# Four half banks for two attention passes, and extra matmuls that nobody reads

### What is the reference?

```python
# attention, on layernorm(x)
qkv = x @ w_attn                                   # 128 query features, 8 key, 8 value
att = einsum('bhqd,bkd->bhqk', q, k) / sqrt(8)     # causal, softmax over k
x = x + einsum('bhqk,bkd->bhqd', softmax(att), v) @ w_proj
# expert layer, on rmsnorm(layernorm(x)) * gamma
sim = einsum('pbnhd,hkpd->pbnhk', q, keys)         # 8 heads, 32 keys on each of two sides
scores, pk = top_k(top_k(sim[0], 16) + top_k(sim[1], 16), 16)
h = gelu(einsum('bnd,bnhkd->bnhk', xn, down[idx])) * softmax(scores)
x = x + einsum('bnhk,bnhkd->bnd', h, up[idx])
```

### Which lines change?

The two passes use four pieces of 512 columns, two in `score[2]` and two in `score[1]`, so step u waits for ScalarE's reading of step u-4. The second set of transposes (`acc_transposes(.., 1)`, which writes `score[1]`) now waits until ScalarE has read the whole pass ahead of it. A new function `keep_busy` issues matmuls of a 128x128 identity with 256 columns of `sel` into memory that nobody reads: 40 and 16 in the prologue, 2 after each of the first six steps of the second pass, and 4 after each of the last four pair tiles of a turn.

```diff
--- before.py
+++ after.py
@@ -32,6 +32,7 @@
 PAIRS = sum(na * nb for _, na, nb in PAIR_BLOCKS)
 BANK = 512
 MAX_STEPS = 12
+ATT_BANKS = 4
 BUFS = 3
 
 
@@ -162,7 +163,7 @@
 
 
         score = [ctx.enter_context(nc.psum_tensor(f"score{n}", [P, EXPERTS], FP32)) for n in range(BUFS)]
-        att = [score[2][:, n * BANK:(n + 1) * BANK] for n in range(2)]
+        att = [score[2 - n // 2][:, (n % 2) * BANK:(n % 2 + 1) * BANK] for n in range(ATT_BANKS)]
         misc = [ctx.enter_context(nc.psum_tensor(f"misc{n}", [P, BANK], FP32)) for n in range(2)]
 
 
@@ -533,10 +534,10 @@
                     eng.wait_ge(max_step, at(max_step, b, 0))
                 if u < 4:
                     dst = halves[0][:, 4 * u:4 * u + 4, 0, :]
-                    src = att[u % 2][:, :].rearrange("p (h k) -> p h k", h=4)
+                    src = att[u % ATT_BANKS][:, :].rearrange("p (h k) -> p h k", h=4)
                 else:
                     dst = late_scores[:, 2 * (u - 4):2 * (u - 3), :].rearrange("p h k -> p (h k)")
-                    src = att[u % 2][:, :]
+                    src = att[u % ATT_BANKS][:, :]
                 eng.activation(dst, src, ACT.Copy).then_inc(max_kept, 1)
 
             def max_back(b):
@@ -554,7 +555,7 @@
                     dst = probs0[:, 2 * u:2 * u + 2, :].rearrange("p h t -> p (h t)")
                 else:
                     dst = probs1[:, 4 * (u - 8):4 * (u - 7), :].rearrange("p h t -> p (h t)")
-                eng.activation(dst, att[u % 2][:, :], ACT.Exp, scale=float(HD) ** -0.5).then_inc(att_probs, 1)
+                eng.activation(dst, att[u % ATT_BANKS][:, :], ACT.Exp, scale=float(HD) ** -0.5).then_inc(att_probs, 1)
 
             def age_x2(b):
 
@@ -1062,12 +1063,12 @@
             def scores_for_max(b, u):
 
                 if u == 0:
-                    if later(b):
-                        eng.wait_ge(att_probs, at(att_probs, b, 0))
                     eng.wait_ge(ahead_in, every(ahead_in, b))
-                elif u > 1:
-                    eng.wait_ge(max_kept, at(max_kept, b, u - 1))
-                bank = att[u % 2]
+                if u >= ATT_BANKS:
+                    eng.wait_ge(max_kept, at(max_kept, b, u - ATT_BANKS + 1))
+                elif later(b):
+                    eng.wait_ge(att_probs, at(att_probs, b - 1, MAX_STEPS - ATT_BANKS + u + 1))
+                bank = att[u % ATT_BANKS]
                 nh, nk, h0, j = (4, P, 4 * u, 0) if u < 4 else (2, T, 2 * (u - 4), 1)
                 for n in range(nh):
                     eng.matmul(bank[:, n * nk:(n + 1) * nk], q_ahead[:, h0 + n, j * P:(j + 1) * P],
@@ -1093,9 +1094,9 @@
                         eng.wait_ge(max_kept, every(max_kept, b))
                     else:
                         eng.wait_ge(prob_masked, at(prob_masked, b - 2, TILES * FH - 1))
-                elif u > 1:
-                    eng.wait_ge(att_probs, at(att_probs, b, u - 1))
-                bank = att[u % 2]
+                elif u >= ATT_BANKS:
+                    eng.wait_ge(att_probs, at(att_probs, b, u - ATT_BANKS + 1))
+                bank = att[u % ATT_BANKS]
                 if u < 8:
                     nq, k, q = T, k_stack[:, 0:P], q_stack[:, 2 * u:2 * u + 2, :]
                 else:
@@ -1149,6 +1150,8 @@
             def hidden_units(b, j):
                 if later(b):
                     eng.wait_ge(gated, at(gated, b - 1, j + 1))
+                else:
+                    eng.wait_ge(max_kept, every(max_kept, b + 2))
                 for c in range(CH):
                     ins = eng.matmul(score[j][:, c * P:(c + 1) * P], wdt[:, c * P:(c + 1) * P],
                                      xn_t[:, j * P:(j + 1) * P], start=True, stop=True)
@@ -1185,7 +1188,9 @@
                                      start=True, stop=True)
                 ins.then_inc(scores_made, 1)
 
-            def acc_transposes(b, j):
+            def acc_transposes(b, j, reader, of_batch):
+                if j == 1:
+                    eng.wait_ge(reader, every(reader, of_batch))
 
                 eng.wait_ge(prob_masked, every(prob_masked, b))
                 if j == 1 and isinstance(b, int) and b == BATCHES - 1:
@@ -1206,6 +1211,11 @@
                 if chunks[-1] == CH - 1:
                     ins.then_inc(down_made, 1)
 
+            def keep_busy(bank, count):
+
+                for _ in range(count):
+                    eng.matmul(bank[:, 0:T], ident_h[:, :], sel[:, 0:T], start=True, stop=True)
+
             def prologue():
                 eng.wait_ge(ident_in, 16)
                 xhat_transpose(0, setup_pool, 0)
@@ -1213,11 +1223,13 @@
                 project_qkv(0, xhat_t_made, 0)
                 xhat_transpose(1, v_next_made, 0)
                 eng.wait_ge(setup_dve, 3)
+                keep_busy(score[1], 40)
                 for u in range(MAX_STEPS):
                     scores_for_max(0, u)
                 project_qkv(1, qk_rest_made, 0)
                 fold_keys()
                 max_transpose(0, v_next_made, 1)
+                keep_busy(score[1], 16)
                 eng.wait_ge(unit_step, 1)
                 eng.matmul(score[0][:, 0:BANK], all_ones[:, :], wkey_sq[:, :], start=True,
                            stop=True).then_inc(norms_made, 1)
@@ -1241,10 +1253,12 @@
 
             def iteration(i, d, f, a, m, p):
                 if a:
+                    eng.wait_ge(max_t_made, every(max_t_made, i + 1))
                     for u in range(6):
                         scores_for_probs(i + 1, u)
+                        keep_busy(misc[0], 2)
                 if d:
-                    acc_transposes(i - 1, 0)
+                    acc_transposes(i - 1, 0, prob_masked, i - 1)
                 if a:
                     for u in range(6, 8):
                         scores_for_probs(i + 1, u)
@@ -1274,7 +1288,12 @@
                     for u in range(6, MAX_STEPS):
                         scores_for_max(i + 2, u)
                 if d:
-                    acc_transposes(i - 1, 1)
+                    if m:
+                        acc_transposes(i - 1, 1, max_kept, i + 2)
+                    elif a:
+                        acc_transposes(i - 1, 1, att_probs, i + 1)
+                    else:
+                        acc_transposes(i - 1, 1, prob_masked, i - 1)
                 if f:
                     hidden_units(i, 0)
                 if a:
@@ -1320,9 +1339,13 @@
                         pair_scores(i, 1, n, a, m)
                     if d:
                         expert_output(i - 1, n // 2, range(4 * (n % 2), 4 * (n % 2) + 4), reader, of_batch)
+                if m:
+                    eng.wait_ge(max_t_made, every(max_t_made, i + 2))
                 if f:
                     for h in range(4, FH):
                         pair_scores(i, 1, h, a, m)
+                        if m:
+                            keep_busy(misc[0], 4)
 
             schedule(eng, prologue, iteration)
```

### What did one profiled run look like?

How to read it: one execution, slowest core, us unless ns; L and a number is a source line. 1 busy time by engine, 2 the same in 40 slices (tenths; PEclk the granted TensorE clock), 3 DMA queues, 4 the chain that set the end, 5 groups by cost and what they waited for, 6 DMA issues and landing times.

```text
span 1237.2 us, 21178 instructions
## 1 busy us (share of the span) xinstructions
PE 923.1 (75%) x5537; PEld 486.3 (39%) x5554; DVE 927.3 (75%) x4050; ACT 722.8 (58%) x1008; POOL 654.8 (53%) x371
## 2 busy tenths in 40 slices
PE   2784869687786968688796968778696877878544
PEld 1431425334343533434353443435344344534333
DVE  1325396987959597795959779595977959598997
ACT  1342574756657574665757466565756657574742
POOL 1100183764918276492927548292755829274843
PEclk9985766868778686877868686877868687777777
DMA  5211111020112102011110202011110201100000
GB/s 142 31 14 30 14 30 15 8 39 0 33 13 33 14 11 35 0 34 13 33 14 14 32 0 37 9 33 14 20 26 0 40 7 29 15 9 2 5 1 9
DMA packets 51537, 26.50 MB, mean 21 GB/s; under 512 B 5168, under 2 KB 51120, under 8 KB 51312
## 3 DMA queue, kind: packets, MB, share of 16 engines
q1 hardware_dynamic: 51504, 26.11, 12.9%
HBM read 19.93 MB, written 5.24 MB: 20 GB/s over the span
## 4 chain that ended last, share of the span: by engine, by line
PE 50%; DVE 30%; issue 9%; ACT 7%; DMA 2%; SPq 1%; DVEq 1%; POOL 0%; ACTq 0%; POOLq 0%
DVE prob L906 12%; PE score L1103 8%; PE misc L1123 7%; PE score L1073 6%; PE score L1105 5%; PE score L1076 5%; DVE late_scores L773 5%; PE score L1196 4%; ACT prob L636 4%; PE score L1153 3%; PE score L1184 3%; PE misc L1125 2%; PE misc L1163 2%; DVE cand_left L870 2%; ACT late_scores L540 2%
## 5 line engine op out<-in xcount | busy, mean ns | idle before, releaser
L445 POOL TENSOR_TENSOR acc<-acc,prob 128x1024 f32<-128x1024 f32 x186 | 441.2, 2372 | 16.6 <-DVE prob L906 0.5
L906 DVE SCALAR_TENSOR_TENSOR prob<-score,cut,prob 128x1024 f32<-128x1024 f32 x256 | 316.4, 1278 | 26.2 <-ACT prob L636 25.0
L636 ACT ACTIVATE prob<-score,neg_lse,unit 128x1024 f32<-128x1024 f32 x256 | 299.5, 1201 | 56.3 <-PE score L1184 37.3
L1184 PE MATMUL score<-sel,pieces_t 128*128 128x512 f16 x512 | 172.7, 433 | 121.4 <-DVE prob L906 119.1
L418 POOL TENSOR_TENSOR scale<-bounded,half_neg 128x2 f32<-128x2 f32 x16 | 11.2, 703 | 375.3 <-DVE bounded L817 375.3
L557 ACT ACTIVATE probs<-score 128x512 f32<-128x512 f32 x192 | 114.7, 597 | 140.6 <-PE score L1105 120.0
L1103 PE MATMUL score<-q_stack,k_stack 49*128 49x512 bf16 x192 | 110.8, 577 | 58.3 <-DVE prob L906 29.0
L788 DVE RECIPROCAL y_t<-misc 128x256 f32<-128x256 f32 x16 | 28.1, 1758 | 146.3 <-PE misc L1125 146.3
L540 ACT ACTIVATE late_scores<-score 128x512 bf16<-128x512 f32 x128 | 74.5, 597 | 104.9 <-PE score L1076 103.9
L1184 PEld LDWEIGHTS score<-sel,pieces_t 128*128 128x128 f16 x512 | 39.5, 103 | 213.5 <-DVE prob L906 187.1
L1073 PE MATMUL score<-k_ahead,q_ahead 48*128 48x256 bf16 (+1 forms) x512 | 96.0, 306 | 28.8 <-DMA q_ahead<-q_scratch 13.2
(11 more groups left out here) (111 smaller groups left out, 1556.9 us busy)
## 6 DMA issues: line engine op xcount, KB each, us to landing
q_ahead<-q_scratch SPq DMA_DIRECT2D x96, 64.0 KB
q_stack<-q_scratch SPq DMA_DIRECT2D x96, 64.0 KB
q_scratch<-qk_piece SPq DMA_DIRECT2D x16, 192.0 KB, 2.4
xin<-x SPq DMA_DIRECT2D x16, 128.0 KB, 4.5
xres<-x SPq DMA_DIRECT2D x16, 128.0 KB, 5.0
out<-fin SPq DMA_DIRECT2D x16, 128.0 KB, 5.5
k_ahead<-qk_piece SPq DMA_DIRECT2D x96, 4.0 KB
k_stack<-qk_piece SPq DMA_DIRECT2D x96, 4.0 KB
```

The source lines that it names most:

```text
L445: eng.tensor_tensor(acc[:, j, :], so_far, prob[:, j * FH + h, :], ALU.add).then_inc(acc_added, 1)
L636: eng.activation(prob[:, g, :], score[g % BUFS][:, :], ACT.Exp, bias=neg_lse[:, j, h:h + 1], scale=unit[:, :]).then_inc(prob_made, 1)
L906: eng.scalar_tensor_tensor(prob[:, g, :], score[g % BUFS][:, :], cut[:, j, h:h + 1], prob[:, g, :], ALU.is_ge, ALU.mult).then_inc(prob_mas ...
L1184: ins = eng.matmul(score[g % BUFS][:, cols], pieces_t[:, j, h, :], sel[:, cols], start=True, stop=True)
```

### What were the times without the change?

| | |
|---|---|
| median of 3 runs | 1240.45 us (1239.9 to 1243.85) |
| the profiled execution | 1239.02 us, of which the span in the profile is 1237.2 us |
| TensorE (PE) busy | 923.1 us, 75% of the span |
| VectorE (DVE) busy | 927.3 us, 75% |
| ScalarE (ACT) busy | 722.8 us, 58% |
| GpSimd (POOL) busy | 654.8 us, 53% |
| mean granted clock of TensorE | 0.763 of full speed |
| chain that ended last, by engine | PE 50%, DVE 30%, issue 9%, ACT 7%, DMA 2% |

### Did it help?

Run time went down by 3.1%.

The changed kernel takes 1200.91 us (median of 4 runs, 1199.99 to 1205.56) against 1240.76 us before: ratio 0.9686, 95% interval 0.9665 to 0.9706. It is faster, by 3.1%, about a third of what was forecast.

The account below looks back on a forecast made before the run. The prediction took PE to set the pace for nearly half of each 71.7 us iteration. Savings of 15 x 9 = 135 us, plus about 5 in the prologue, less some 15 for clock falls, gave 1,115 us (range 1,080 to 1,170).

Parts of the forecast that it names:

- the extra matmuls before and within the second pass should keep the clock at its upper level: Around the second attention pass: extra matmuls hold PE's clock up, first six steps about 0.75 us each, others about 0.61 us.
- the term of 15 us: Over the whole run: some 15 us taken off the saving for iterations in which the clock still falls.
- The prediction's way to a slower kernel: Second pass: extras fail to hold the clock, adding 4 us in each of fifteen iterations; about 1,300 us, slower chance 0.06.
- The four half banks: Probability (second) pass: four half banks let ScalarE's exponentials run back to back; no separate size given.
- The size of a turn at the high clock: Per 71.7 us iteration: about 9 us of VectorE's 7.2 + 3.3 us waits go, attention ending just before key selection.
- the second pass at 4 us saved: In the probability pass, the second attention pass: an estimated 4 us saved per iteration.
- The first half of the pass for the maxima: In the first half of the maximum pass: an estimated 2.5 us saved per iteration.
- the weighting 1.8 us (about 2): In the weighting of the values, which took 7.1 us at clock 0.75: about 2 us saved per iteration.
- The prologue: Ahead of the loop's iterations: the prologue was to give about 5 us more.

### Why the forecast missed: the clock was not held

**The main cause.** The prediction (1,115 us, 1,080 to 1,170) took it that the extra matmuls keep TensorE's clock at 2.4 GHz through the second attention pass in nearly all turns. In the trace they did so in one full turn of thirteen, which took 62.5 us instead of 71.7 us. In the other twelve the clock fell to 1.2 GHz 0.8 to 1.7 us after the pass began. Just ahead of the fall was a nearly empty stretch: the last pair tile with its four extras was done, and TensorE stood idle for 1.67 us until VectorE's mask released the pass. With sixteen extras behind that tile instead of four the idle time was 0.36 us, the clock stayed high through the second pass in all of these turns, and the kernel took 1107.13 us. That is inside the predicted range, from 1.3 us more per turn of matmuls that nobody reads. The step that failed is thus "the extra matmuls before and within the second pass should keep the clock at its upper level". With it failed the term of 15 us that the prediction took off for turns in which the clock still falls: such turns were twelve of thirteen, and the time came out 86 us above the forecast.

What the runs do not separate is whether the shorter idle time or the twelve further matmuls in front of it hold the clock, as one edit brings both. In the traces of all these kernels, from the third turn on, every second pass that was entered at the high clock behind 1.67 us of idle time or more saw the clock fall within 1.7 us, and none that was entered so behind 1.31 us or less did. (In the one turn held high by the change it was 1.31 us, and the clock had come back only 2.8 us ahead of the pass.) No run changed the idle time by itself, or the place of the pass in time.

**Where the 40 us come from.** From the turns in which the clock came back early. In six full turns it was low for 6.8 us of the pass instead of 24 us, and they took 64.5 to 67.6 us: (7.2 + 4.1 + 5.3) twice, 33 us. These three lengths differ by a second low stretch behind the weighting of the values: the turns of 67.6 us had it from 25.2 to 32.0 us after the start of the pass, over the transposes and hidden units that the residual addition waits for, those of 66.2 and 66.4 us from 25.5 to 29.0 us, and those of 64.5 us only from 35.2 us on, when the addition was done. One turn kept the clock high: 9 us. The six turns with the long low stretch gained 0.1 to 0.3 us each. The turn with the last second pass lost 3.0 us (59.2 to 62.2 us), since it has its extras at the low clock, and the first turn lost 1.2 us (64.0 to 65.2 us). The extras within the pass carry the six shorter turns: with these left out the kernel took 1228.3 us, and only the one early turn was short. With those behind the pair tiles left out it took 1207.58 us, and its interval overlaps the change's.

**The extras' price at the low clock was seen, and its weight was not.** The prediction's way to a slower kernel was that the extras do not hold the clock and put 4 us on TensorE's path in each turn. It took 0.33 us for each of twelve extras. Two of them took 0.43 us at the low clock and make a step 1.30 us long instead of 0.87 us, 2.6 us in six steps. Even so the long turns were no longer than before. Part is won back in the pass, where the four banks alone were worth 0.9 us: the values' weighting starts only 1.4 us later, at 22.5 us against 21.1 us, and ends 0.8 us later. The rest is won behind it, where the kernel before had a second low stretch (31.6 to 35.0 us after the start of the pass) over the transposes and the hidden units, which these turns do not have: from the end of the weighting to the residual addition it is 7.6 us against 8.7 us.

**The four half banks.** The prediction gave them a share of the gain, as they let ScalarE run back to back. With the banks alone the kernel took 1240.38 us, ratio 0.9988 (0.9970 to 1.0005): at the low clock TensorE's 0.87 us a step is above ScalarE's 0.61 us, and more banks bring little: the weighting started 0.9 us earlier, and the turn was as long as before. With the extras but two banks it took 1255.17 us, so beside the extras the banks are worth some 54 us. What the traces show of it is twofold. Where the clock was high, TensorE with two banks waited for ScalarE's reading at the start of the pass for the maxima, 0.37 and 0.53 us, and the clock fell 14.5 and 15.0 us after the start of the second pass, which it did not with four; that these waits are the cause is likely, and not shown. In the later turns it is a matter of where the fall comes: with four banks a long turn takes 71.4 to 71.6 us, and the fall of the clock comes later in each following pass, at 0.83, 0.99, 1.08 and 1.11 us; from 1.11 us on the low stretch is the short one. With two banks the long turn takes 71.8 us, and the next fall comes earlier (0.94, 0.82, 0.77 us, then 0.87 and 0.79 us in turn), so that the short stretch is never reached again. In the kernel without the extras behind the pair tiles falls at 1.09 and 1.10 us already gave the short stretch. That a difference of 0.3 us in the length of a turn decides it is read from these traces; no run moved the fall by itself.

**The size of a turn at the high clock was right.** The prediction took 9 us off a turn of 71.7 us, because VectorE's key selection would end after TensorE's attention work. The turn held high took 62.5 us, and of VectorE's waits for the attention result and the last transposes, 7.2 and 3.3 us, 1.1 us were left. In the run with sixteen extras full turns took 61.4 us; VectorE began on the attention result when its own selection was over, and the wait of 7.2 us was gone. The extras in the pass add nothing there: with sixteen behind the last tile and none in the pass the kernel took 1106.39 us.

The parts of the sum were less sure than their total. The prediction put the second pass at 4 us saved, while its step lengths (0.87 us down to 0.75 us in six steps and to 0.61 us in the other six) give 2.3 us. With sixteen extras TensorE began the pass for the maxima 9.9 us after the start of the second pass instead of 15.1 us, 5.1 us saved, as the transposes between the steps run faster too. The first half of the pass for the maxima saved 2.4 us (2.5 predicted) and the weighting 1.8 us (about 2).

**The prologue gave nothing.** The prediction put 5 us on it; the first residual addition came at 79.9 us instead of 80.8 us, and with the four banks and no extras at all at 79.6 us. The timeline of TensorE in the kernel after:

```profile
14.60 6.13 PE L1217 MATMUL score<-sel,ident_h 128*128 128x256 f16 x40
27.99 0.61 PE L1074 MATMUL score<-k_ahead,q_ahead 48*128 48x128 bf16 x4 [7.26 <-DMA q_ahead<-q_scratch]
```

and its windows behind the forty extras and over the first pass:

```profile
25.00:28.00 3.00, 0.01 (x1) 0.02 (x2) 0.00 (x0) 0.00 (x0) 0.00 (x0) 0.50 0.42 53
28.00:39.00 11.00, 10.53 (x43) 3.63 (x45) 0.00 (x0) 6.50 (x11) 0.00 (x0) 0.50 0.45 57
```

The extras did their work between 14.6 and 20.7 us; then TensorE waited 7.26 us for a transfer, and the clock was low again before the first step at 28.0 us.

By the Trainium skill, "TensorE: Matmul & The Clock Gate", section "What's actually happening", the array's clock follows how busy TensorE has been of late, and has two levels only. The trace agrees on the levels: every recorded value is 0.50 or 1.00. The same section lets a busy stretch bring the upper level back; here being busy by the profile was not enough, since TensorE was busy for 16.53 of 17.00 us at a granted clock of 0.50.

### What carries over to other kernels?

Put matmuls that are to keep a clock up where TensorE is idle ahead of the work that matters, up to its release: here going from 1.67 us of idle time to 0.36 us took another 94 us off, after the 40 us of the change as it stood. Look for the bracket with the idle time in front of the first slow instruction. Extras inside the slow stretch are paid at the slow rate; here they brought the clock back early in six turns of twelve. And look at every turn of a loop: an average clock of 0.79 stood for turns at full speed and turns that had gained nothing.

### What was not expected of the hardware?

- TensorE stays at 1.2 GHz for 24 us of nearly unbroken work in passes of 48- and 49-row bf16 matmuls, with mask matmuls and transposes between them (busy 16.53 of 17.00 us), yet holds 2.4 GHz through the very same pass when it enters it high (the run with no extras in the pass: clock 1.00 over its first 8 us, fall only at 21.3 us).
- A fall of the clock at 1.08 us after the start of the pass was followed by 24 us of low clock and one at 1.11 us by 6.8 us, both seen twice. Turns of one loop, with the same instructions, took 71.6 and 64.5 us one after the other.
- Changes that alone did nothing (the banks, 0.9988) or harm (the extras with two banks, 1.0104) together gave 0.9686. The parts of this change do not add up.
- The granted clock recorded for the first stretch did not fit the matmuls' lengths. In the page of the kernel before the first two slices of 31 us read full clock:

```profile
PEclk9985766868778686877868686877868687777777
```

  but a 49-row matmul of 512 columns took 0.54 us there (between 58 and 69 us), as it does at a recorded 0.50.
